# Layer 1 of the first batch taken between the last layer-0 tiles, in a kernel of four layers in split fp32

## What was changed

- `w1_full` and `raw` start 4 KB, one tile, ahead of layer 0's weights, so slot q needs layer-0 tile q - 1 of the last duo to be done, and slot 0 needs none. The tile loads move up, and those of tiles 8 to 10 are issued among them.
- ScalarE and VectorE prepare streamed tile i right after they evict tile i of the last duo, and evict the layer-1 tiles in between.
- TensorE takes layer-1 tile i - 3 of batch 0 after layer-0 tile i of the last duo (i = 3 to 7), and the other three tiles after layer 0.
- For room, `stage` (of the output) shares its place with `x1_stage`; `in2` of even batches and `in3` change places, as the layer-1 results of batch 0 are now written while the last duo's x is still in use.

```diff
@@ -36,6 +36,8 @@
 
 RAW_RING = 8
 RING = 4
+
+LEAD = 3
 GATE_STEPS = 22
 
 
@@ -92,7 +94,10 @@
             return ctx.enter_context(nc.semaphore(name))
 
         KB = 1024
-        at_w0_hi, at_w0_lo = region(32 * KB), region(32 * KB)
+
+        at_w1_full = region(36 * KB)
+        at_raw = region(36 * KB)
+        at_w0_hi, at_w0_lo = at_w1_full + 4 * KB, at_raw + 4 * KB
         at_in0 = [region(32 * KB), region(32 * KB)]
         at_raw_x = region(16 * KB)
         at_lora = region(17 * KB)
@@ -110,7 +115,8 @@
         a0_raw = placed(at_in1, "a0_raw", [P, KT, P], F32)
         b0_raw = placed(at_in1 + 4096, "b0_raw", [P, D], F32)
         wr_raw = placed(at_in1 + 8192, "wr_raw", [P, KT, EXPERTS], F32)
-        x1_stage = sb("x1_stage", [P, 2, 2, COLS], F32R)
+        at_stage = region(8 * KB)
+        x1_stage = placed(at_stage, "x1_stage", [P, 2, 2, COLS], F32R)
         gated = sb("gated", [P, TT, ER])
         gatedT_hi = sb("gatedT_hi", [P, COLS], F32R)
         gatedT_lo = sb("gatedT_lo", [P, COLS], F32R)
@@ -124,13 +130,13 @@
         stat = sb("stat", [P, 8, TT])
 
 
-        w1_full = placed(at_w0_hi, "w1_full", [P, OT, KT, P], F32)
-        raw = placed(at_w0_lo, "raw", [P, RAW_RING, KT, P], F32)
+        w1_full = placed(at_w1_full, "w1_full", [P, OT, KT, P], F32)
+        raw = placed(at_raw, "raw", [P, RAW_RING, KT, P], F32)
         hi_ring = placed(at_in0[0], "hi_ring", [P, RING, KT, P], F32R)
         lo_ring = placed(at_in0[0] + 16 * KB, "lo_ring", [P, RING, KT, P], F32R)
         in1 = [placed((at_in1, at_lora)[s], f"in1_{s}", [P, 2, KT, TOKENS], F32R) for s in range(2)]
-        in2 = [placed(at_in0[1] + s * 16 * KB, f"in2_{s}", [P, 2, KT, TOKENS], F32R) for s in range(2)]
-        in3 = placed(at_raw_x, "in3", [P, 2, KT, TOKENS], F32R)
+        in2 = [placed((at_raw_x, at_in0[1])[s], f"in2_{s}", [P, 2, KT, TOKENS], F32R) for s in range(2)]
+        in3 = placed(at_in0[1] + 16 * KB, "in3", [P, 2, KT, TOKENS], F32R)
 
         a3_raw = sb("a3_raw", [ROWS3, D])
         a3_split = sb("a3_split", [ROWS3, D], F32R)
@@ -138,7 +144,7 @@
         b3_split = sb("b3_split", [P, KT, REP, 2, RANK], F32R)
         l1_rest = sb("l1_rest", [P, 2, TOKENS])
         rank_rows = sb("rank_rows", [ROWS3, TOKENS], F32R)
-        stage = sb("stage", [P, PAIRS, 2 * TOKENS])
+        stage = placed(at_stage, "stage", [P, PAIRS, 2 * TOKENS], F32)
 
         ident = sb("ident", [P, P])
         first_key = sb("first_key", [P, EXPERTS])
@@ -235,7 +241,9 @@
                 layer, t, i = TILES[q]
                 slot = q % RAW_RING
                 if q < RAW_RING:
-                    sp.wait_ge(l0_done, OT * (DUOS - 1) + q + 1)
+
+                    if q > 0:
+                        sp.wait_ge(l0_done, OT * (DUOS - 1) + q)
                     sp.dma_start(w1_full[:, q, :, :].rearrange(flat), w1[q]).then_inc(w1_landed[q], 16)
                 else:
                     sp.wait_ge(lo_ready, q - RAW_RING + 1)
@@ -280,18 +288,22 @@
                 if n + 1 < DUOS:
                     for c in range(QUARTERS):
                         load_x(n + 1, c)
+                else:
+                    load_tile(0, None)
                 for i in range(OT):
                     store_x1(n, i)
                     if n == 1 and i == 0:
                         load_in1(0)
-                    if n == DUOS - 1 and i >= 1:
-                        load_tile(i - 1, None)
-            load_tile(OT - 1, None)
+                    if n == DUOS - 1:
+                        if i + 1 < OT:
+                            load_tile(i + 1, None)
+                        if 1 <= i <= 3:
+                            load_tile(RAW_RING + i - 1, None)
             load_in1(1)
 
             sp.wait_ge(ids_landed, 16)
             expert = id_of(0)
-            for q in range(RAW_RING, len(TILES)):
+            for q in range(RAW_RING + 3, len(TILES)):
                 layer, t, i = TILES[q]
                 if layer == 2 and i == 0 and t > 0:
                     expert = id_of(t)
@@ -495,10 +507,14 @@
                     else:
                         base0(n, i)
                     up0(n, i)
+                    if n == DUOS - 1 and i >= LEAD:
+                        layer1(i - LEAD, 0, i - LEAD)
                 if n + 1 < DUOS:
                     turn(n + 1)
 
             for q, (layer, t, i) in enumerate(TILES):
+                if q < OT - LEAD:
+                    continue
                 if layer == 1:
                     layer1(q, t, i)
                 else:
@@ -556,7 +572,7 @@
                                    scale=coeff_pair[:, t, 0:1]).then_inc(sign_ready, 1)
 
             def split_tile(q):
-                if q + 1 < len(TILES):
+                if OT < q + 1 < len(TILES):
                     sign(q + 1)
                 act.wait_ge(full_ready, q + 1)
                 if q >= RING:
@@ -593,6 +609,10 @@
                 act.wait_ge(l3_done, PAIRS * t + p + 1)
                 if t > 0:
                     act.wait_ge(out_stored, 16 * (PAIRS * t))
+                elif p == 0:
+
+                    for s in range(2):
+                        act.wait_ge(x1_stored[s], 32 * OT // 2 * DUOS)
                 act.activation(stage[:, p, :], bank[l2_bank(t, 2 * p)], ACT.Copy).then_inc(staged, 1)
                 if t < BATCHES - 1:
                     act.wait_ge(staged, PAIRS * t + p + 1)
@@ -644,14 +664,16 @@
                             copy_down(n + 1)
                         if i == 6:
                             gap_exp(n + 1)
-                    elif i == 3:
-                        sign(0)
-                    elif i >= 4:
-                        split_tile(i - 4)
+                    else:
+                        if i > LEAD:
+                            after_tile(i - LEAD - 1)
+                        sign(i)
+                        split_tile(i)
                 if n + 1 < DUOS:
                     split_gated(n + 1)
 
-            for q in range(RING, len(TILES)):
+            sign(OT)
+            for q in range(OT, len(TILES)):
                 after_tile(q - RING)
                 split_tile(q)
                 if q - RING in AFTER_L2:
@@ -869,14 +891,16 @@
                             choose(n + 1)
                         if i == 6:
                             gate(n + 1)
-                    elif i == 3:
-                        finish(0)
-                    elif i >= 4:
-                        split_tile(i - 4)
+                    else:
+                        if i > LEAD:
+                            after_tile(i - LEAD - 1)
+                        finish(i)
+                        split_tile(i)
                 if n + 1 < DUOS:
                     split_gated(n + 1)
 
-            for q in range(RING, len(TILES)):
+            finish(OT)
+            for q in range(OT, len(TILES)):
                 after_tile(q - RING)
                 split_tile(q)
                 if q - RING in AFTER_L2:
```

## The program it belongs to

```python
# layer 0: base + gated LoRA, top 2 of 8 experts
base = einsum('btd,od->bto', x, W)
h = einsum('btd,erd->bter', x, A)
x = x + base + 2.0 * einsum('bter,bte,eor->bto', h, gates, B)
# layer 1: W and the mask of this batch
x = x + einsum('bsi,oi->bso', x, W1) + b + einsum('bsi,bio->bso', x, 2 * mask - 1) * coeff
# layer 2: one of 8 weight matrices
x = x + einsum('bsi,boi->bso', x, weight[ids])
# layer 3: rank 16
x = x + einsum('bnr,bor->bno', einsum('bni,bri->bnr', x, B3[ids]), A3[ids])
```

## The kernel as it stood

| | before |
|---|---|
| median of 3 runs (lowest to highest) | 638.28 us (637.72 to 638.61) |
| the profiled execution, time / span | 637.61 us / 635.8 us |
| TensorE (PE) busy | 622.9 us, 98% |
| VectorE (DVE) busy | 408.7 us, 64% |
| ScalarE (ACT) busy | 329.1 us, 52% |
| all DMA, mean | 206 GB/s |
| granted TensorE clock, mean | 0.998 |

### Profiler output for the unedited kernel

One profiled execution on the slowest core, in us unless ns is written; L12 is line 12 of the kernel. 1 busy time (PEld: TensorE's weight loads), 2 busy tenths in 40 slices (PEclk: granted clock), 3 DMA queues, 4 the chain that ended last, 5 costly groups with the idle time before them and its releaser, 6 DMA issues.

```text
span 635.8 us, 10020 instructions
## 1 busy us (share of the span) xinstructions
PE 622.9 (98%) x3912; PEld 562.8 (89%) x3912; DVE 408.7 (64%) x628; ACT 329.1 (52%) x430; POOL 6.0 (1%) x15
## 2 busy tenths in 40 slices
PE   8999999999999999899999999999999999999996
PEld 6978888888888888699999999999999999999996
DVE  4671422242141167899978979979979979979852
ACT  5341121122011146677776777766766867866551
POOL 1200000000000000000000000000000000000000
PEclk9999999999999999999999999999999999999999
DMA  7722292253212889996776786786786786576411
GB/s 286 312 67 99 85 344 68 67 182 116 68 66 82 267 248 347 355 348 213 298 252 202 301 234 219 299 238 221 294 237 217 292 245 207 186 224 210 129 68 67
DMA packets 49809, 131.25 MB, mean 206 GB/s; under 512 B 5730, under 2 KB 23138, under 8 KB 48738
## 3 DMA queue, kind: packets, MB, share of 16 engines
q1 hardware_dynamic: 45442, 122.75, 56.8%
q10 hardware_dynamic: 4320, 7.87, 3.3%
HBM read 105.43 MB, written 25.17 MB: 205 GB/s over the span
## 4 chain that ended last, share of the span: by engine, by line
PE 92%; DMA 4%; ACT 1%; DVE 1%; SPq 1%; issue 0%; POOL 0%; ACTq 0%; DVEq 0%
PE sums L327 92%; DMA raw<-in_mask 2%; DMA w_raw<-in_w 1%; DMA x<-x_stage 0%; DVE w_lo L670 0%; ACT w_hi L517 0%; SPq L201 0%; PE sums L417 0%; ACT raw L555 0%; DVE in L676 0%; DVE lo_ring L771 0%; ACT stage L596 0%; ACT in L525 0%; POOL w_raw L320 0%; DVE x_stage L745 0%
## 5 line engine op out<-in xcount | busy, mean ns | idle before, releaser
L327 PE MATMUL sums<-in,hi_ring 128*128 128x256 f32 (+1 forms) x1536 | 261.9, 320 | 2.9 <-DVE in L787 2.8
L327 PEld LDWEIGHTS sums<-in,hi_ring 128*128 128x128 f32 x1536 | 219.6, 191 | 20.3 <-DVE in L787 3.5
L771 DVE TENSOR_TENSOR lo_ring<-raw,hi_ring 128x1024 fp32r<-128x1024 f32 x128 | 156.0, 1219 | 12.3 <-ACT hi_ring L566 11.8
L566 ACT ACTIVATE hi_ring<-raw 128x1024 fp32r<-128x1024 f32 x128 | 134.6, 1052 | 17.9 <-DVE raw L759 9.6
L327 PE MATMUL sums<-in,lo_ring 128*128 128x256 f32 x1024 | 143.2, 283 | 0.0
L327 PEld LDWEIGHTS sums<-in,lo_ring 128*128 128x128 f32 x1024 | 135.9, 191 | 5.0
L327 PE MATMUL sums<-in,w_hi 128*128 128x512 f32 x512 | 136.3, 398 | 1.6 <-ACT in L525 0.8
L327 PEld LDWEIGHTS sums<-in,w_hi 128*128 128x128 f32 x512 | 93.2, 188 | 20.0 <-issue 1.5
L745 DVE TENSOR_TENSOR x_stage<-sums,x_stage 128x512 fp32r<-128x512 f32 x32 | 22.1, 691 | 130.8 <-ACT x_stage L545 130.8
L545 ACT ACTIVATE x_stage<-sums 128x512 fp32r<-128x512 f32 x32 | 19.1, 598 | 155.2 <-PE sums L327 151.9
L759 DVE TENSOR_TENSOR raw<-raw,w_full 128x1024 f32<-128x1024 f32 x64 | 78.1, 1220 | 22.0 <-ACT raw L555 21.8
(11 more groups left out here) (76 smaller groups left out, 271.6 us busy)
## 6 DMA issues: line engine op xcount, KB each, us to landing
raw<-in_mask SPq DMA_DIRECT2D x64, 512.0 KB, 4.6
raw<-in_w SPq DMA_DIRECT2D x64, 512.0 KB, 4.0
x<-x_stage SPq DMA_DIRECT2D x64, 256.0 KB, 2.7
in<-x SPq DMA_DIRECT2D x8, 2048.0 KB, 8.4
raw_x<-in_x SPq DMA_DIRECT2D x16, 512.0 KB, 6.6
out<-stage ACTq DMA_DIRECT2D x30, 256.0 KB, 4.1
w_raw<-in_w SPq DMA_DIRECT2D x8, 512.0 KB, 13.2
w_full<-in_w SPq DMA_DIRECT2D x8, 512.0 KB, 4.4
```

The source lines that it names most:

```text
L327: mm = pe.matmul(o, w, v, start=first and n == 0, stop=last and n == len(parts) - 1, skip_group_check=True)
L566: act.activation(hi_ring[:, q % RING, :, :], raw[:, q % RAW_RING, :, :], ACT.Copy).then_inc(hi_ready, 1)
L771: dve.tensor_tensor(lo_ring[:, q % RING, :, :].rearrange(flat), raw[:, q % RAW_RING, :, :].rearrange(flat), hi_ring[:, q % RING, :, :].bit ...
```

## Measured

The kernel now needs 0.59% less time.

The changed kernel takes 634.35 us (median of 4 runs, 634.21 to 634.76) against 638.05 us before (4 runs, 637.72 to 638.61): a ratio of 0.9941, 95% interval 0.9927 to 0.9954, a gain of 3.7 us. In a second, later set of runs it was 634.2 against 638.18 us, ratio 0.9926 (0.9909 to 0.9943).

What follows compares the result with a forecast made beforehand. The prediction took TensorE to bound the kernel, busy 622.9 of 635.8 us. It summed 638.28 - 2.9 (wait removed) + 0.5 (new wait for batch 1's load) = 635.9 us, range 635.0 to 637.7 us.

Steps and rivals of the forecast that it cites:

- TensorE runs without a break behind the change: From 268.94 us on TensorE runs 359.51 us without a break, so idle time before that moves the end one for one.
- VectorE needs 3.3 us a tile: Eight layer-1 tiles after layer 0: VectorE's 3.3 us a tile against TensorE's 2.83 us makes TensorE wait 2.8 us.
- the late mask (11.81 us): Ahead of the layer-1 tiles, a mask queued behind batch 1's 2 MB load took 11.81 us; named as a further cause.
- 2.9 us go: Just ahead of 262.70 us, TensorE's 2.8 us wait for VectorE goes, about 2.9 us with the small gaps around it.
- Batch 1's x1 lands 11.6 us after layer 0: After layer 0: load issued 2.6 us later, taking 9 us, against 11.3 us of work; 0.3 us wait, 0.5 us booked.
- The way to a slower kernel: Batch 1's load takes 11.9 us (3.2 us wait), starving next tiles by 2 us: 640.6 us; chance of slower 0.06.

## Afterwards

### Why the gain was larger than predicted

The prediction was 635.9 us (635.0 to 637.7), a gain of 2.4 us; measured were 634.35 us and 3.7 us. The direction was right, the size too small, and the time lies 0.65 us below the range.

**The main cause of the gain is that the mask of streamed tile 8 no longer comes late.** Before, it queued behind a 2 MB load (batch 1's x1) and landed 11.8 us after its issue; ScalarE stood idle for it for 4.10 us and VectorE for 2.44 us, with the eviction that TensorE needed for tile 7 behind them in VectorE's order. Moving only the loads of tiles 8 to 10 ahead of that 2 MB load in the kernel before took it from 638.0 to 634.36 us, within the noise the whole measured gain. The two kernels reach the same time with different remainders: with only these loads moved, TensorE's tiles still lose 1.26 us to late VectorE work, so the late mask is 3.90 - 1.26 = 2.6 us of the loss of before; the changed kernel has neither loss, but a new one of 1.07 us for batch 1's x1.

Point by point:

- *TensorE runs without a break behind the change, so what it idles there moves the end one for one.* Right. From the landing of batch 1's x1 on, the changed kernel ran 362.31 us for 2612 matmuls, against 359.51 us for 2596 before and 2.79 us for the 16 more.
- *VectorE needs 3.3 us a tile against TensorE's 2.83 us and so fell behind; this made the wait.* Wrong as the main cause. With seven eighths of one of VectorE's two whole-tile passes left out for the tiles concerned, the kernel took 637.83 against 638.0 us, and the pause was 2.67 us, against 2.60 us with the full work. VectorE's pace (3.12 us a tile without idle time) is a real but smaller part, and it takes a late start as well. With the masks of tiles 8 to 10 in time, TensorE's tiles started 3.06 to 3.17 us apart instead of 2.79 us, 1.26 us over four tiles, but there VectorE had stood still for 1.04 us for the mask of tile 6. With all loads and the first preparations early, and TensorE's order as before, VectorE kept the same 3.12 us a tile and TensorE waited for nothing. The prediction had the late mask (11.81 us) in view and gave it a second place; the idle time of an engine that is said to be behind should have decided it.
- *2.9 us go.* Too small: this term, the removed loss, measures 3.9 us from start to start of the tiles (3.16, 5.66, 3.17 and 3.07 us against 2.79 us). The waits of 2.8 us in the list, and 2.9 us with the gaps around, leave out the time in which a stalled TensorE still counts as busy. The Trainium skill, "Perfetto Trace Analysis", opening note, says that matmul busy time is a bad metric for how close a kernel is to its limit, because matmuls are pipelined. These traces agree that it misleads: busy time fell by 0.6 us (622.9 to 622.3 us) with no matmul removed.
- *Batch 1's x1 lands 11.6 us after layer 0, TensorE has 11.3 us of work, so 0.3 us of wait; 0.5 us booked.* Right in kind, too small. The load took 9.20 us (9 us assumed) but was issued 2.7 us after layer 0, four tiles took 4 x 2.79 = 11.2 us, and the loss was 1.07 us. With one layer-1 tile more behind layer 0 it is gone: 633.02 us. The way to a slower kernel that the prediction named was this load taking 11.9 us and starving the tiles after it. It took 9.20 us, and the next tiles started 2.91 and 2.79 us apart.
- *Clock.* Not in the prediction, so put at nothing. In one of two traces of the kernel before, the pause ahead of tile 7 (2.34 us) was followed by a granted clock of 0.50; in the other (2.60 us) the clock stayed at 1.00. From the last duo to layer 3's last rank product the two took 438.18 and 437.36 us, so the dip costs about 0.8 us net where it occurs. All eight executions of the changed kernel had a mean clock of 0.997 to 0.999, against 0.996 or less in 25 of 36 of the kernel before: the change removes the pause and, as far as these show, the dip.

The sum in the traces: 3.90 - 1.07 = 2.83 us, about the 2.8 us between the spans. The prediction's 2.4 us had 1.0 us too little in the removed loss and 0.57 us too little in the new wait, so that part of the first miss was made up by the second; that is luck. The rest up to 3.7 us is that a profile is one execution. The kernel before had a span of 635.8 us in its first trace and a median span near 636.2 us in later executions, +0.4 us, which fits the clock dip, at least in part; the changed kernel had 633.0 us in its first trace and a median span of 632.5 us over its four executions, +0.5 us. What made the latter is not settled.

Nor was taking layer 1 between the layer-0 tiles itself what helped. With the early loads and the early preparation of the first four tiles kept, and all eight layer-1 tiles taken after layer 0 as before, the kernel took 633.5 us, 0.7 to 0.85 us less than the changed one, for then eight tiles instead of four cover the load of batch 1's x1.

### What to carry to other kernels

When one engine waits for another, look whether that other was busy or itself idle just before: here VectorE was named as the releaser, and a late mask several steps back was the main cause. In an engine with a fixed order, a prefetch step placed ahead of urgent work can turn a late transfer into a stall of that work, so large loads that are needed late belong behind small ones that are needed soon. And size a stall by the distance of the starts of equal tiles and over several executions, not by idle time in one trace.

### What the runs showed of the hardware that wasn't expected

A short pause of TensorE can cost more than itself. After 2.34 us (second trace of the kernel before) the granted clock read 0.74, 0.50 and 0.90 in three windows of 2 us from 262 us on, and after 2.67 us (less work on VectorE) 0.54 from 262.3 to 266 us; after 2.60 us in the first trace it stayed at 1.00. 0.50 is the lower level of 1.2 GHz; the values between are taken as windows in which it changed. The Trainium skill, "TensorE: Matmul & The Clock Gate", Part 1, says that this clock gate has two states, 1.2 and 2.4 GHz, and that how busy TensorE was recently sets which. The traces agree on the lower level (0.50), and show beside it that pauses of nearly equal length end either way. Pauses of 0.79 and 1.32 us ahead of batch 1's first tile were followed by a clock of 1.00 in both traces of the changed kernel.
